# Expert attention: an explicit order of jobs for the first pair, a new periodic order, and normalisations shared with ScalarE

**Trace summary.** One profiled execution on the slowest core, in us unless ns is written; L12 is line 12 of the kernel. 1 busy time (PEld: TensorE's weight loads), 2 busy tenths in 40 slices (PEclk: granted clock), 3 DMA queues, 4 the chain that ended last, 5 costly groups with the idle time before them and its releaser, 6 DMA issues. The chain is left out here.

```text
span 2245.9 us, 33123 instructions
## 1 busy us (share of the span) xinstructions
PE 2112.8 (94%) x12452; PEld 1104.5 (49%) x12452; DVE 1626.7 (72%) x2021; ACT 1433.9 (64%) x1754; POOL 816.9 (36%) x684
## 2 busy tenths in 40 slices
PE   6988799999999999999999999999999999587999
PEld 3666334444444444444444444444444433366887
DVE  5656777888877788888788888788888784475332
ACT  2332367777777777777777777777777767246442
POOL 2413135444444444454445444444454432122000
PEclk9988699999999999999999999999999999798999
DMA  2002123223222322232232222222322220100000
GB/s 74 1 18 76 51 72 105 86 94 106 78 78 81 102 94 90 79 105 82 84 104 97 81 78 100 81 89 94 103 83 81 83 78 24 72 1 1 10 10 19
DMA packets 100841, 159.76 MB, mean 71 GB/s; under 512 B 27577, under 2 KB 28985, under 8 KB 100281
## 3 DMA queue, kind: packets, MB, share of 16 engines
q1 hardware_dynamic: 100680, 157.64, 20.7%
HBM read 33.71 MB, written 3.15 MB: 16 GB/s over the span
## 5 line engine op out<-in xcount | busy, mean ns | idle before, releaser
L1358 DVE TENSOR_REDUCE experts_nmx<-ps 128x2 f32<-128x1024 f32 x1024 | 1222.5, 1221 | 331.5 <-PE ps L1193 327.0
L1309 ACT ACTIVATE experts_prob<-ps 128x1024 f32<-128x1024 f32 x1024 | 1023.3, 1025 | 379.2 <-PE ps L1207 369.4
L1223 PE MATMUL ps<-experts_prob,experts_vs 128*32 128x512 f32 x4096 | 542.9, 609 | 0.2 <-ACT experts_prob L1309 0.2
L1207 PE MATMUL ps<-experts_qs,experts_ks 50*128 50x512 f32 x2048 | 451.3, 453 | 19.4 <-DVE experts_nmx L1358 15.7
L1193 PE MATMUL ps<-experts_ks,experts_qs 48*128 48x512 f32 x2048 | 439.9, 440 | 18.4 <-DVE experts_nmx L1358 15.2
L1207 PEld LDWEIGHTS ps<-experts_qs,experts_ks 50*128 50x128 f32 x2048 | 190.1, 185 | 371.6 <-issue 156.2
L1502 POOL TENSOR_TENSOR experts_parts<-experts_raw,experts_parts 128x512 fp32r<-128x512 f32 x128 | 164.4, 1285 | 440.8 <-PE ps L1207 433.7
L1193 PEld LDWEIGHTS ps<-experts_ks,experts_qs 48*128 48x128 f32 x2048 | 196.3, 188 | 245.0 <-DVE experts_nmx L1358 91.4
L1495 POOL CAST experts_parts<-experts_raw 128x512 fp32r<-128x512 f32 x128 | 78.2, 611 | 380.3 <-DMA experts_ks<-experts_parts 357.3
L1223 PEld LDWEIGHTS ps<-experts_prob,experts_vs 128*32 128x32 f32 x4096 | 84.7, 108 | 187.1 <-issue 153.9
L1273 PE MATMUL ps<-expert_weights_wo,experts_onT 128*128 128x256 f32 x512 | 130.8, 399 | 14.9 <-POOL experts_onT L1534 13.9
(11 more groups left out here) (192 smaller groups left out, 1986.3 us busy)
## 6 DMA issues: line engine op xcount, KB each, us to landing
experts_qs<-experts_parts SPq DMA_DIRECT2D x384, 128.0 KB, 2.8
experts_ks<-experts_parts SPq DMA_DIRECT2D x384, 128.0 KB, 2.8
experts_nd<-experts_out_sb SPq DMA_DIRECT2D x128, 128.0 KB
experts_nd<-kept SPq DMA_DIRECT2D x128, 128.0 KB
expert_weights_gated<-in_e_qk SPq DMA_DIRECT2D x8, 512.0 KB, 3.7
experts_qs<-experts_nm SPq DMA_DIRECT2D x256, 8.0 KB
main_x<-in_x SPq DMA_DIRECT2D x4, 512.0 KB, 6.2
expert_weights_wv<-in_e_v SPq DMA_DIRECT2D x8, 256.0 KB, 2.7
```

The costliest lines, as they stand in the source:

```text
L1207: last = nc.tensor.matmul(pair_of("attend", m, a)[:, j, :], ks[m % 2][rows, 2 * g + p, k * P:(k + 1) * P], qs[m % 2][rows, 2 * g + p, :], ...
L1223: last = nc.tensor.matmul(OUT[32 * j:32 * (j + 1), :], vs[m % 2][:, k, G4 * g + j, :, :].rearrange("p d a -> p (d a)"), prob[:, k, j, :], ...
L1309: nc.scalar.activation(prob[:, k, 2 * p:2 * p + 2, :], pair_of("attend", m, a), ACT.Exp, scale=DH ** -0.5)\
L1358: nc.vector.tensor_reduce(nmx[:, q, :, slot], pair_of("maxima", m, a), AX.X, ALU.max, negate=True)\
```

**Timings so far.**

| what | value |
|---|---|
| time, median of 3 | 2247.82 us (2245.77 to 2251.66) |
| time of the profiled execution, its span | 2247.67 us, 2245.9 us |
| busy PE, DVE, ACT, POOL | 94%, 72%, 64%, 36% |
| mean granted TensorE clock | 0.968 |
| first maxima on VectorE, last | starts at 203.6 us, 1876.1 us |
| 1880 to 1900 us: PE busy, ACT busy of 20 us | 18.29, 18.13 |
| 1910 to 1920 us: PE busy of 10 us | 8.19 |

**Task.**

```python
h = x @ rW1.T + rb1                      # router
h = relu(layernorm(h) * ln_g + ln_b)
probs = softmax(h @ rW2.T + rb2)         # top 2 of 8, renormalised -> gates
for each expert:                         # 8 experts, 4 batches of 512 rows, 16 heads of 16
    q, k, v = x @ qw.T + qb, x @ kw.T + kb, x @ vw.T + vb
    o = softmax(q k^T / 4) v
    acc += (o @ ow.T + ob) * gate
```

**Modification.** Four things. (1) The steps up to maximum 16 of the first pair stand in a list of their own, in which the first maxima come between the router's parts; the ones written to the buffers of values are set by GpSimd in the stage before, the router's weights are loaded there too, and of the first 12 DMAs of rows ScalarE's queue issues six. (2) PLAN is another order: attends of a pair begin at its maximum number 23, and the two halves of "add" stand in one period. (3) Two of four normalisations of the first stage, one of four ahead of the experts, and the router's, are scaled by ScalarE with a bias worked out on VectorE; the low part of the first x is made by GpSimd. (4) In both context attentions the first two projection jobs use banks that needn't wait for the values' evacuation. Some semaphores that only joined two steps of one engine are merged.

```diff
+def normalise_scaled(nc, t, b, out, src):
+    for i in range(TB):
+        k = b * TB + i
+        last = nc.scalar.activation(out[:, k, :], src[:, k, :], ACT.Identity, bias=t.std[:, k:k + 1], scale=t.rstd[:, k:k + 1])
+    return last
...
+            def shift(b):
+                tiles = slice(b * TB, (b + 1) * TB)
+                inverted(b)
+                nc.vector.scalar_tensor_tensor(t.std[:, tiles], t.x_mv[:, tiles, 0], -1.0, t.rstd[:, tiles], ALU.mult, ALU.mult)\
+                    .then_inc(shifted, 1)
...
+                if b < 2:
+                    shift(b)
+            for b in range(2, B):
+                inverted(b)
+                normalise(nc, t, b, xn, t.x, t.x_mv).then_inc(xn_ready, 1)
...
+                if b < 2:
+                    act.wait_ge(shifted, b + 1)
+                    normalise_scaled(nc, t, b, xn, t.x).then_inc(x_normed, 1)
...
+            weights.ones(nc)
             weights.split(nc, pool, 0)
+            pool.wait_ge(kept, 1)
+            pool.wait_ge(weights.xh_made, 1)
+            nc.gpsimd.tensor_tensor(weights.xl[:], t.xnT[:, :, 0:S], weights.xh[:].bitcast(F32), ALU.subtract)\
+                .then_inc(weights.x_split, 1)
...
-            for b in range(B):
+            nc.vector.scalar_tensor_tensor(t.std[:, TB:2 * TB], t.x_mv[:, TB:2 * TB, 0], -1.0, t.rstd[:, TB:2 * TB],
+                                           ALU.mult, ALU.mult).then_inc(inverse, 1)
+            for b in (0, 2, 3):
                 normalise(nc, t, b, xn, t.x, t.x_mv).then_inc(xn_ready, 1)
-            dve.wait_ge(kept, 1)
-            dve.wait_ge(weights.xh_made, 1)
-            nc.vector.tensor_tensor(weights.xl[:], t.xnT[:, :, 0:S], weights.xh[:].bitcast(F32), ALU.subtract)\
-                .then_inc(weights.x_split, 1)
...
+            act.wait_ge(inverse, 2)
+            normalise_scaled(nc, t, 1, xn, t.x).then_inc(scaled, 1)
...
+            def job_bank(j):
+                return 2 * ((j + 2) % 4)
...
-                pe.wait_ge(v_taken, B)
                 for j in range(len(jobs) + rotary):
                     if j < len(jobs):
                         kind, b, c = jobs[j]
+                        if j == 2:
+                            pe.wait_ge(v_taken, B)
...
 PLAN = (
-    ("maxima", 2, 0), ("attend", 1, 1), ("attend", 1, 2), ("values", 0, 14), ("max_split", 1, 1),
-    ("maxima", 2, 1), ("attend", 1, 3), ("split_w", -4, 0), ("evacuate", 0, 3), ("values", 0, 15),
...
-    ("maxima", 2, 29), ("evacuate", 1, 2), ("project_taken", 4, 0), ("attend", 1, 28), ("keep", -1, 0),
-    ("move_split", 1, 1), ("attend", 1, 29), ("split_x", -2, 0), ("project", 4, 1, 0), ("project", 4, 1, 1),
-    ("project", 4, 1, 2), ("move_out", -1, 3), ("attend", 1, 30), ("project_high", -3, 2),
-    ("maxima", 2, 30), ("attend", 1, 31), ("move_max", 0, 1), ("values", 1, 12), ("split_low", -3, 2),
-    ("attend", 2, 0),
-    ("maxima", 2, 31), ("values", 1, 13), ("project_taken", 4, 1),
+    ("maxima", 2, 0), ("attend", 1, 9), ("attend", 1, 10), ("max_split", 1, 1), ("max_taken", 1, 1), ("values", 1, 2),
+    ("maxima", 2, 1), ("row_max", 1, 1), ("attend", 1, 11), ("evacuate", 1, 0),
+    ("maxima", 2, 2), ("values", 1, 3),
...
+    ("maxima", 2, 16), ("attend", 1, 25), ("values", 1, 10), ("move_split", -1, 1), ("attend", 1, 26),
+    ("maxima", 2, 17), ("attend", 1, 27), ("row_max", 2, 0), ("move_max", -2, 1), ("move_out", -2, 0),
+    ("values", 1, 11), ("max_taken", 2, 0), ("evacuate", 1, 2),
...
+    ("maxima", 2, 21), ("attend", 1, 31), ("values", 1, 13), ("project_high", -5, 2),
+    ("maxima", 2, 22), ("attend", 2, 0), ("attend", 2, 1), ("values", 1, 14), ("added_up", 0, 0),
+    ("split_low", -5, 2), ("project_high", -5, 3), ("keep", -3, 1), ("evacuate", 1, 3), ("values", 1, 15),
+    ("maxima", 2, 23), ("move_split", 0, 0), ("attend", 2, 2),
+    ("maxima", 2, 24), ("spread", -3, 1), ("values", 2, 0), ("attend", 2, 3), ("project_taken", 4, 0),
...
+    ("maxima", 2, 31), ("project_taken", 4, 1), ("norm", -7, 0), ("values", 2, 1),
...
-ROUTE_BEFORE = {("project", 0, 2, 0): [("route_hidden", None, b) for b in range(B)] + [("route_norm", None, b) for b in range(B)],
-                ("maxima", 0, 0): [("route_turn", None, b) for b in range(B)],
-                ("maxima", 0, 6): [("route_read", None, None)]}
-for b in range(B):
-    ROUTE_BEFORE["maxima", 0, 1 + b] = [("route_logits", None, b)]
-for i in range(PICKS):
-    ROUTE_BEFORE["maxima", 1, 2 + 4 * i] = [("route_pick", None, i)]
-FIRST_AFTER = {("project_taken", 0, 3): [("values_taken", 0, 0), ("values_taken", 0, 1)],
-               ("project", 0, 3, 2): [("project_v", 0, 0), ("project_v", 0, 1)],
-               ("maxima", 0, 4): [("project", 1, 0), ("project_taken", 1, 0)],
-               ("maxima", 0, 6): [("project", 1, 1), ("project_taken", 1, 1)]}
...
+def first_steps():
+    def split(m, a):
+        return [("project_taken", m, a), ("project_high", m, a), ("split_low", m, a)]
+    def maxima(*which):
+        return [("maxima", 0, a) for a in which]
+    def route(kind, *batches):
+        return [(f"route_{kind}", None, b) for b in batches]
+    steps = job("project", 0, 0) + split(0, 0) + job("project", 0, 1) + split(0, 1) + route("hidden", 0)
+    steps += job("project", 0, 2) + [("project_taken", 0, 2), ("move_split", 0, 0)] + route("hidden", 1)
+    steps += job("project", 0, 3) + [("project_taken", 0, 3)] + route("hidden", 2, 3) + route("root", 0, 1, 2, 3)
+    steps += job("project_v", 0, 0) + [("values_taken", 0, 0)] + maxima(0, 1)
+    steps += job("project_v", 0, 1) + [("values_taken", 0, 1)] + route("inverse", 0, 1) + maxima(2) + route("inverse", 2, 3)
+    steps += route("scale", 0, 1, 2, 3) + maxima(3) + job("project", 1, 0) + [("project_taken", 1, 0)] + maxima(4, 5)
+    steps += job("project", 1, 1) + [("project_taken", 1, 1)] + maxima(6)
+    for b in range(B):
+        steps += route("turn", b) + maxima(7 + b)
+    for b in range(B):
+        steps += route("logits", b) + maxima(11 + b)
+    return steps + job("project", 1, 2) + [("project_taken", 1, 2)] + maxima(15, 16) + [("route_read", None, None)]
+FIRST_STEPS = first_steps()
+ROUNDS = range(-8, PAIRS + 10)
+ALL_STEPS = list(FIRST_STEPS)
+for n in ROUNDS:
+    for kind, ahead, *arg in PLAN:
+        step = (kind, n + ahead, *arg)
+        if 0 <= n + ahead < PAIRS and step not in FIRST_STEPS:
+            ALL_STEPS += [PICK_BEFORE[step], step] if step in PICK_BEFORE else [step]
...
+        def move_parts(queue, dst, a, m, c):
+            for g, part in enumerate((Q_PARTS, K_PARTS)[a]):
+                for half in range(0, P, HALF):
+                    queue.dma_start(dst[m % 2][half + g:half + SPLIT_ROWS:3, c * HC // 2:(c + 1) * HC // 2, :].bitcast(F32),
+                                    parts[half:half + HALF, a, part, :].bitcast(F32)).then_inc(qk_moved[c], 16)
...
+                move_parts(sp, qs, 0, m, c)
+                if m or c:
+                    move_parts(sp, ks, 1, m, c)
...
+            def route_scale(r, _, b):
+                act.wait_ge(r_shift, b + 1)
+                for k in range(b * TB, (b + 1) * TB):
+                    last = nc.scalar.activation(r_h[:, k, :], r_h[:, k, :], ACT.Identity, bias=t.std[:, k:k + 1],
+                                                scale=t.rstd[:, k:k + 1])
+                last.then_inc(r_normed, 1)
+            def move_split(r, m, c):
+                if m == 0 and c == 0:
+                    act.wait_ge(low_ready, project_count(0, 1))
+                    move_parts(act, ks, 1, m, c)
...
-            def route_norm(r, _, b):
+            def route_inverse(r, _, b):
                 tiles = slice(b * TB, (b + 1) * TB)
                 dve.wait_ge(r_std, b + 1)
-                nc.vector.reciprocal(t.rstd[:, tiles], t.std[:, tiles]).then_inc(r_inverse, 1)
-                dve.wait_ge(r_inverse, b + 1)
-                for k in range(b * TB, (b + 1) * TB):
-                    last = nc.vector.tensor_scalar(r_h[:, k, :], r_h[:, k, :], t.mv[:, k, 0:1], t.rstd[:, k:k + 1],
-                                                   ALU.subtract, ALU.mult)
-                last.then_inc(r_normed, 1)
+                step(nc.vector.reciprocal(t.rstd[:, tiles], t.std[:, tiles]))
+                nc.vector.scalar_tensor_tensor(t.std[:, tiles], t.mv[:, tiles, 0], -1.0, t.rstd[:, tiles], ALU.mult, ALU.mult)\
+                    .then_inc(r_shift, 1)

...
```

More of the change, by code:

```diff
@@ L454, in _ @@
                             rhs = src[:, kc, :] if kind == "k" else src[:, kc, b * S:(b + 1) * S]
-                            last = nc.tensor.matmul(t.ps[:, 2 * (j % 4), 0:width(jobs[j])],
+                            last = nc.tensor.matmul(t.ps[:, job_bank(j), 0:width(jobs[j])],
                                                     w[kind][:, kc, c * P:(c + 1) * P], rhs, start=kc == 0, stop=kc == KC - 1)
@@ L524, in _ @@
                     out, done = (raw[:, j % 2, 0:n], raw_ready) if rotary else (target(job), taken)
```

(123 more changed lines are left out.)

69 lines of the change are left out of this document (31 added, 38 removed).

**Estimate beforehand.** TensorE was taken to bound the full stretch, VectorE the filling. Terms 12 + 9 + 5 - 3.5 + 2 + 2 + 2 = 28.5 us, less 3 for TensorE-limited stretches, gave 25.5 us: 2222 us, range 2206 to 2238.

**Effect.** The edit cost 0.86% of the run time.

The changed kernel takes 2269.44 us (median of 4, 2262.74 to 2274.26) against 2248.11 us, a ratio of 1.0086 with a 95% interval of 1.0066 to 1.0107. It is slower by 21 us; 2222 us was forecast. The profiled execution took 2262.74 us, at the low end of the four, with a span of 2261.0 us against 2245.9.

The account below looks back on a forecast made before the run.

Parts of the forecast that it names:

- The step that put nothing for the full stretch: With all 32 pairs in flight: TensorE busy 99.67 us of 100, no order of jobs shortens it by much; no term.
- strongest counter-case: Some 30 periods: TensorE waits in each; 1 us a period eats the gain, 2 us ends near 2280; slower 0.05.
- The step that put the first maximum 12 us earlier: Start of the maxima: two queues issue rows by about 189 us, no router work precedes; first maximum at 191.
- The step that put the first exponential another 14 us earlier: Pipeline filling: eight fewer maxima at 1.14 us give 9 us, denser router order 5; first exponential at about 228.
- The step that has eight postponed maxima come back at 3.5 us: Later than the filling: the eight maxima still cost about 0.43 us of TensorE each, taking back 3.5 us.
- a shorter tail: At the last pair: its shorter tail gives about 2 us.
- The step that won 2 us by sharing the normalisation ahead of the experts: Ahead of the experts: a quarter of VectorE's 8.12 us of normalising goes to ScalarE, giving 2 us.
- The step that won 2 us in the first stage and the two attentions: First stage and both attentions: together they give about 2 us.

**Why the prediction was wrong.**

**The main cause.** The new periodic order puts TensorE's transposition of the second half's row maxima right behind maxima 1 of the next pair, where VectorE has mostly not finished splitting them in a high and a low part. In the changed kernel's trace TensorE waited there for 17.7 us between 350 and 1800 us, where before it had waited for 9.7 us in all, elsewhere; the period rose from 51.97 to 52.66 us and 25 periods took 17.4 us more. With that job alone (and its evacuation) moved one maximum and a step of values later, the changed kernel took 2252.9 us instead of 2269.4, which is 16.6 of the 21 us. With the old periodic order and all else changed it took 2251.6 us.

With that job alone moved forward by two maxima in the kernel before, that kernel took 2273.5 us instead of 2249.9. That confirms the place as the cause, but not the wait: there the split was done in time, and TensorE waited 22.9 us at an attend that comes later, for a bank that VectorE's maxima still held.

Why VectorE is late in the changed kernel stands in its trace. GpSimd works beside the split, and the cast and the subtraction of the split take up to 1.20 and 1.15 us, against 0.17 and 0.19 before; where they took no more than 0.23 and 0.19 us (3 places of 27), TensorE did not wait there. The same goes for the kernel before with the new periodic order alone: the subtraction took 0.53 us or more in all 28 places, and TensorE waited 21.4 us. No run moved GpSimd's work, so what the kernel would take with the split undisturbed is not shown.

**The step that put nothing for the full stretch: no order of jobs can make it shorter by much, so the gain lies in the filling.** The first half is true, and half of the matter. TensorE was busy 99.67 us of 100, so the stretch had nothing to win and everything to lose: 0.7 us in each of some 30 periods is 21 us. The prediction named this as its strongest counter-case (1 us a period would eat the gain) and gave slower or same one chance in ten together, but its sum has no term for it. Half of the dependence was to be read in the order of jobs: split in the row of maxima 0, transposition in that of maxima 1, where it had been in that of maxima 3.

**The step that put the first maximum 12 us earlier, since two queues carry the rows.** It came 6 us earlier, at 197.66 us, and TensorE still waited 3.32 us for the rows. (In the three other traces with the same list for the first pair it came at 199.4 to 202.0 us, so even the 6 us are the best of four.) The forecast took the end of issuing for the landing. The second queue shortened the issuing, not the transfer: the twelve DMAs were issued from 184.95 to 189.59 us instead of 184.67 to 193.00, but by their landings in the traces the last came in at 197.07 us, against 195.26 with one queue. The DMAs of ScalarE's queue took 6.1 us from issue to landing (median), where the DMAs of keys had taken 2.8. In the kernel before, the rows were not what the first maximum waited for, since it came 8 us after they had landed; what was won came from taking the router's work out of the way. The Trainium skill says of queues ("DMA: Bandwidth & Descriptors", Issuing engines are not separate DMA queues) that DMAs started by different engines run on the same 16 DMA engines and interleave, and that a second issuer saves only issue time. The trace agrees: 3.7 us of issuing were saved and nothing of the landing.

**The step that put the first exponential another 14 us earlier: eight maxima fewer and a denser order.** Of these 14 us 4.6 came: from the first maximum to the first exponential it took 46.4 us with 23 maxima, where it had taken 51.0 with 31. VectorE's 1.14 us for one maximum was taken as the pace, from a window where that was so (225 to 235 us, VectorE busy 9.21 of 10). It was not so in the whole fill: from 205 to 220 us of the old trace VectorE was busy for 7.46 us of 15 and TensorE for 14.22. In the new one the router's transpositions and logits stand between the maxima, and from 225 to 235 us TensorE is busy for 10.00 us of 10 at a granted 0.50 of its clock, VectorE for 5.04. The router's work was not taken off the path, only moved along it. With 44 extra matmuls there (in the kernel with its transposition moved back), the first exponential came 6.5 us later although the granted clock of that stretch was higher (0.81, not 0.70), so TensorE's work counts in this stretch. A stall of 3.48 us adds to it, at an evacuation that stood behind ScalarE's 16 new scalings; what it costs stayed open, since with the scalings put behind that evacuation the kernel took 2247.5 us instead of 2252.9 and the intervals overlap. With the new periodic order but the old list for the first pair the first exponential came at 239.1 us, earlier than with both (244.0); with the new list but the old order it came at 257.4, later than before (254.6). So in these traces the gain comes from attends that begin eight maxima earlier, and the new list for the first pair won nothing. This is as good as single traces: the changed kernel with its transposition moved back has the same list for the first pair and took 41.8 us instead of 46.4 for the same stretch, at a granted clock of 0.70 instead of 0.64 from 200 to 250 us.

**The step that has eight postponed maxima come back at 3.5 us.** They are in the last stretch, which grew by 6.5 us: 3.5 for them and 2.1 for three more long periods by the terms above, which is argued, not isolated. The forecast 2 us of a shorter tail are hardly to be seen: the last eight matmuls of the job "add" took 3.78 us at about half clock (0.53), where they had taken 1.99 at full clock, which is some 1.5 us of the stretch. The three terms make 7.1 us, so a shorter tail can have won 0.6 us.

**The step that won 2 us by sharing the normalisation ahead of the experts.** It won nothing: VectorE took 8.06 us for 12 tiles, as for 16 before (8.12). A tile takes 0.40 us, but three took 1.69, 1.11 and 2.50 us, beside a filling of buffers (1.80 us), a cast and a subtraction on GpSimd. The cast and the subtraction had slowed two tiles before as well (1.16 and 2.50 us); the filling is new there, and costs what four tiles fewer save. The first transposition moved from 167.79 to 171.14 us, since the slow tiles are now the first three; the last one ended at about 176.2 us, as before.

**The step that won 2 us in the first stage and the two attentions.** It held: VectorE's reciprocal ahead of the experts came 0.8 us earlier, and the last blocks took 1.5 us less.

**Sum.** Up to the last exponential of pair 3 the change won 7.2 us (10.6 at the first exponential, of which the first four pairs, already in the new order, gave back 3.4), and in the last blocks 1.5; 25.5 were forecast. The 25 periods lost 17.4 us and the last stretch of the experts 6.5.

**Left open.** The changed kernel without the misplaced wait is still only level with the kernel before (1.001, 0.9992 to 1.0028): its period is 52.19 us, 0.2 above the old one. That is longer busy time of TensorE and not waits (11.1 us idle from 350 to 1800, against 10.2), and its reason was not found. And the new periodic order alone took 2256.5 us, 13 us less than the whole change, though both traces show nearly the same period (52.52 and 52.66 us). Executions of one kernel with the new order lie up to 20 us apart, and only one of each has a trace: that of the new order alone is its longest (2264.71 us), that of the whole change its shortest (2262.74). The length of an execution goes with its mean granted clock: with the job moved back, 2240.36 us at 0.972 and 2260.53 at 0.965; before, 2244.48 at 0.971 and 2256.44 at 0.964. At the same clock of 0.969 the new order alone took 2250.55 to 2256.50 us and the whole change 2262.74, so the clock goes with the spread but leaves at least 6 of the 13 us open.

**What to carry to other kernels.**

Where one engine is busy 99% of a periodic stretch, check a new order first for each short chain that leaves this engine and comes back (here maxima, split, transposition), and count how much of its own work stands between. Look as well at what GpSimd does beside VectorE's part of the chain: a split of 0.36 us took 1.2 us in the mean here. 0.7 us missing in a period cost more here (17.4 us in 25 periods) than the faster start had brought (7.2). A job that has slack is also filler: ask what its time covered in its old place. And before a start-up is sped up by interleaving, add up the busiest engine's work in it at the clock that it has there.

**What the runs showed of the hardware.**

VectorE's tiles of 128 x 256, 0.40 us alone, took 1.11 to 2.50 us while GpSimd was at work on the SBUF, even beside a plain memset of GpSimd (1.69 us). Each of these three ended 0.14 to 0.15 us behind the end of GpSimd's operation; a tile and a GpSimd subtraction that began within 0.01 us of each other took 2.50 and 2.34 us. In the full stretch a cast of 128 x 32, 0.17 us alone, took up to 1.20 us, and such a cast or subtraction mostly ended 0.04 to 0.05 us behind an operation of GpSimd. The Trainium skill ("SBUF — State Buffer", SBUF: two separate sides) has VectorE, in a mode that uses two ports or with two inputs in SBUF, and GpSimd share one port pair as an exclusive lock for a whole instruction. The trace agrees in that these operations of VectorE ended only with GpSimd's instruction. Moving a fill from VectorE to GpSimd thus cost VectorE time beside it.

TensorE's granted clock stood at 0.50 (1.2 of 2.4 GHz) from 210 to 235 us of the changed kernel while TensorE was busy for all of these 25 us, with weight loads and matmuls of 8 to 512 columns in turn. In the 5 us before (205 to 210 us, granted 0.81 in the mean) TensorE had been busy for 1.52. A busy share of 100% in the profile is not work at full rate.
